# Group A's W_v product in three rounded passes, merged VectorE sums, input-gate tanh ahead of the root, and the last channel in two banks

## The chip, the cores and the metric

One Trainium2 chip, 8 cores. Each core computes one of the 8 sequences; the cores do not talk to each other. The metric is the time in device microseconds of the slowest core, as the median of several runs.

## The reference

For x of shape (8, 1024, 256), with xn the layer norm of x over its last axis (no scale or shift), the result is `x + hawk(xn) + ffn(xn)`.

```python
# hawk, H = 384
gate = xn @ Wg.T;  u = xn @ Wi.T
y  = causal_depthwise_conv(u, conv_w, taps=4) + conv_b
ig = sigmoid(y @ lru_Wi.T + lru_bi);  rg = sigmoid(y @ lru_Wg.T + lru_bg)
alpha = exp(-8 * softplus(lam) * rg);  beta = sqrt(1 - alpha**2 + 1e-6)
h[t] = alpha[t] * h[t-1] + (beta * ig * y)[t]
out1 = (gelu(gate) * h) @ Wo.T
# ffn, width 256
x_prev = xn shifted by one token
xr = mu_r * xn + (1 - mu_r) * x_prev;  xk = mu_k * xn + (1 - mu_k) * x_prev
out2 = sigmoid(xr @ W_r.T) * (relu(xk @ W_k.T)**2 @ W_v.T)
```

## The kernel before

A core handles its 1024 tokens as two groups, A and B, of 512 tokens. Channels lie on the 128 partitions and tokens along the free axis, so a product gives for each output channel block c a PSUM tile of 128x512, exactly one bank. Model width 256 is KD = 2 blocks, hidden width 384 is KH = 3. There are three PSUM tensors: psA and psB with 3 banks each, psC with 2. They are used again and again, and each reuse waits for the engine that empties the bank.

A product is made in one of two ways. `full_product` (L342) multiplies float32 operands as they are; the trace shows each such matmul as two records. `product` (L329) works on rounded operands of type float32r: the operand is split into a rounded part `_hi` and a rest `_lo`, and three passes are added up: w_hi with x_hi, w_lo with x_hi, w_hi with x_lo. The `_hi` part is a copy with rounding (`round_weight` L599 and `high` L705 on ScalarE), the `_lo` part a subtraction on VectorE (`split_weight` L815, `low` L881). Before, all products run rounded but four: W_k and W_r of group A and W_v of both groups run at full precision.

Each engine executes its own list in the order written, with semaphores between them. TensorE's list is at L568 to L595, with u, k, r, gate and input gate of A, u of B, recurrence gate and v of A, then gate, recurrence gate, input gate, k, r and v of B, and last the output products onto the PSUM tiles of v. v[A] lies in psC, v[B] in banks 0 and 1 of psA. `receptance_times_v` multiplies these tiles in place by (1 + tanh), the output product adds Wo's part onto them, and `finish` (L915) computes 0.5 times that plus x into `acc`, from where SyncE's queue writes it out. The last piece of group B (`end_parts`) is written out from ScalarE's queue.

```python
end_parts = [(0, slice(0, T)), (1, half_tokens[0]), (1, half_tokens[1])]
```

Both halves of channel block 1 of B wait for the same last matmul, as they share a bank.

SyncE issues the loads: x of A, W_i and the parameters (`par`), W_g, W_k, W_r, lru_Wi; after the first u, x of B; after k of A, lru_Wg and Wo; after the first input gate of A (`sp_eng.wait_ge(ig_ready[0], 1)`), W_v; then x transposed for A and B, which the last sum needs (`x_res`, in the buffers of `x_in`).

ScalarE also computes tanh, exp, sqrt, relu, square and gelu, which need different tables. `preload_table` (L713) puts a load where it is wanted: seven in all. For group B the order is three recurrence gates with their exp, tanh of input gates 0 and 1, the root table, three roots, relu and square of k, the gelu table, tanh of input gate 2, tanh of r, gelu, and three casts of z. VectorE computes the conv taps (`tap` L863), the mixes, the lows, products and scans (L1005 to L1009), z and the finishes.

Of the kernel before, what the change touches and what calls it, by code (L numbers as in the profile page):

```python
# [12 lines left out]
P = 128  # L13
# [47 lines left out]
def hawk_rwkv_block(nc: bass.Bass, x: bass.AP, x_t: bass.AP, weights: bass.AP, params: bass.AP, out_t: bass.AP, D, H):  # L61
# [11 lines left out]
    SPLIT = ("Wi", "Wg", "lru_Wi", "lru_Wg", "Wo", "W_k", "W_r")  # L73
# [8 lines left out]
    with ExitStack() as ctx:  # L82
# [21 lines left out]
        v_psum = [psC[:, :, :], psA[:, 0:KD, :]]  # L104

# [16 lines left out]
        xk = sb("xk", [P, KD, T])  # L122
        xr = sb("xr", [P, KD, T])
        xk_hi = sb("xk_hi", [P, KD, T], F32R)
        xr_hi = sb("xr_hi", [P, KD, T], F32R)
        xk_lo = sb("xk_lo", [P, KD, T], F32R)
        xr_lo = sb("xr_lo", [P, KD, T], F32R)
# [33 lines left out]
        z_lo = [zA_lo, y_lo]  # L161

# [14 lines left out]
        def whole(tile, name):  # L177
            _, k, n = WCOL[name]
            return tile[:, SCOL[name]:SCOL[name] + k * n]

# [24 lines left out]
        w_hi_ready = {n: sem(f"w_hi_ready_{n}") for n in SPLIT}  # L205
        w_lo_ready = {n: sem(f"w_lo_ready_{n}") for n in SPLIT}
# [24 lines left out]
        xk_hi_ready = sem("xk_hi_ready")  # L231
        xk_lo_ready = sem("xk_lo_ready")
        xr_hi_ready = sem("xr_hi_ready")
        xr_lo_ready = sem("xr_lo_ready")
# [6 lines left out]
        y_lo_ready = sems("y_lo_ready", KH)  # L241
        k_ready = sem("k_ready")
        k_taken = sem("k_taken")
        ksq_ready = sem("ksq_ready")
        gate_ready = sem("gate_ready")
# [13 lines left out]
        iyB_ready = sems("iyB_ready", KH)  # L259
# [21 lines left out]
        def _(sp_eng):  # L281
# [19 lines left out]
            load_weight("lru_Wg")  # L301
            load_weight("Wo")
            sp_eng.wait_ge(ig_ready[0], 1)
            load_weight("W_v")
# [10 lines left out]
            for n, (c, t) in enumerate(end_parts[:-1]):  # L315
# [5 lines left out]
        def _(pe):  # L321
# [89 lines left out]
            def project_k(g):  # L411
# [3 lines left out]
                else:  # L415
# [3 lines left out]
                    pe.wait_ge(xk_hi_ready, 1)  # L419
# [6 lines left out]
                else:  # L426
                    for c in range(KD):
                        last = product(k_psum[g][:, c, :], "W_k", c, xk_hi, xk_lo, xk_lo_ready if c == 0 else None, 1)
                last.then_inc(k_ready, 1)

            def project_r(g):
# [3 lines left out]
                else:  # L435
                    pe.wait_ge(ig_taken[0], 2)
                    pe.wait_ge(ig_taken[1], 2)
                    pe.wait_ge(w_lo_ready["W_r"], 1)
                    pe.wait_ge(xr_hi_ready, 1)
                pe.wait_ge(xr_ready, g + 1)  # L440
                for c in range(KD):
                    if g == A:
                        last = full_product(r_psum[:, c, :], "W_r", c, xr)
                    else:
                        last = product(r_psum[:, c, :], "W_r", c, xr_hi, xr_lo, xr_lo_ready if c == 0 else None, 1)
# [7 lines left out]
            def gate_product_as_y_comes(g, dst, name, ready):  # L453
# [29 lines left out]
                if g == A:  # L483
                    transpose_B()
                for c in range(KH):
# [112 lines left out]
        def _(act):  # L598
# [64 lines left out]
            def square_k(g):  # L663

                act.wait_ge(k_ready, g + 1)
                if g == B:
                    act.wait_ge(v_ready, 1)
# [477 lines left out]
```

## Time and profile before

| | us |
|---|---|
| median of three runs (lowest, highest) | 84.23 (84.15, 84.23) |
| profiled execution, its own time | 84.2 |
| its span on the slowest core, core 0 | 82.2 |
| spans of all cores | 81.3 to 82.2 |
| TensorE busy on core 0 | 76.2 (93% of the span) |
| VectorE busy | 70.9 (86%) |
| ScalarE busy | 58.9 (72%) |
| granted TensorE clock, core 0 | 1.000 of full speed throughout |

Times within an execution count from the start of the core's span. The span is from the first to the last instruction; about 2.0 us of the execution lie outside it. "Busy" of TensorE says only that matmuls were in flight, since they are pipelined: the start of one to the start of the next is its price in a row of them, not its duration. In the same way instructions of ScalarE and VectorE that follow each other directly overlap by some 0.1 us, so that the sum of their durations is a little more than the time that they take.

### The profile page before, as it was taken

To read this page: it belongs to the slowest core of one execution; us is meant where nothing else is said; L and a number is where in the kernel's file an instruction comes from. 1 tells how busy PE (TensorE), PEld (TensorE's weight loads), DVE (VectorE), ACT (ScalarE), POOL (GpSimd) and SP (SyncE) were. 2 spreads that over 40 slices of the span, in tenths; PEclk is the share of its full clock that TensorE was granted. 3 is DMA by queue.
4 is the path that set the end of the run, shared out by engine and by line. 5 is a ranking of instruction groups with operands and counts; after the bars stand their busy time and mean duration, and the time that the engine had idled before them with its cause. 6 is when DMAs were issued, how large, how long until landed. Compare 5 with 4: busy or idle time off the path is not lost.

```text
span 82.2 us, 1015 instructions; the slowest of 8 cores (81.3 to 82.2 us)
## 1 busy us (share of the span) xinstructions
PE 76.2 (93%) x334; PEld 58.3 (71%) x334; DVE 70.9 (86%) x109; ACT 58.9 (72%) x86; POOL 16.5 (20%) x50
## 2 busy tenths in 40 slices
PE   2968999999999999999999999999999999999930
PEld 2966997445888887888854888888888864786810
DVE  0257999998999997999999999999999984999950
ACT  6014997579789999499879999459899699626000
POOL 4003988784008940020000000000000000000000
PEclk9999999999999999999999999999999999999999
DMA  1933998849400006950000000000000000000093
GB/s 30 251 105 80 267 187 203 274 82 289 153 12 0 0 0 186 233 218 4 0 0 0 8 0 0 0 0 0 0 0 0 0 0 0 0 0 0 22 361 128
DMA packets 3140, 6.36 MB, mean 77 GB/s; under 512 B 448, under 2 KB 704, under 8 KB 3136
## 3 DMA queue, kind: packets, MB, share of 16 engines
q1 hardware_dynamic: 2992, 6.18, 27.5%
q10 hardware_dynamic: 144, 0.13, 0.5%
q8 instruction: 2, 0.03, 0.2%
q14 instruction: 2, 0.02, 0.1%
HBM read 5.26 MB, written 1.05 MB: 77 GB/s over the span
## 4 chain that ended last, share of the span: by engine, by line
PE 86%; DMA 5%; DVE 3%; ACT 1%; SPq 0%; DVEq 0%; issue 0%
PE psA L323 33%; PE psB L323 29%; PE psC L323 12%; DMA x_in<-x 5%; PE psA L533 5%; PE psC L533 5%; PE psC L365 1%; DVE stats L792 1%; DVE xn L812 1%; PE psB L356 1%; DVE acc L917 1%; ACT w_hi L606 1%; SPq L286 0%; DVEq L82 0%; ACT std L612 0%
## 5 line engine op out<-in xcount | busy, mean ns | idle before, releaser
L874 DVE SCALAR_TENSOR_TENSOR y<-psA,par,y 128x511 f32<-128x511 f32 (+2 forms) x18 | 12.5, 738 | 0.2
L715 ACT ACT_TABLE_LOAD x7 | 9.0, 1283 | 0.8 <-PEq L1137 0.7
L323 PE MATMUL psB<-y_hi,w_hi 128*128 128x512 f32 x18 | 7.0, 389 | 0.0
L323 PE MATMUL psB<-y_hi,w_lo 128*128 128x512 f32 x18 | 7.0, 389 | 0.0
L323 PE MATMUL psB<-ident 128*128 128x128 f32 x28 | 5.1, 355 | 1.5 <-POOL minus_half L1084 1.5
L792 DVE BATCH_NORM_STATS2 stats<-x_in 128x6 f32<-128x256 f32 x8 | 3.0, 417 | 3.6 <-DMA x_in<-x 3.6
L323 PEld LDWEIGHTS psB<-ident 128*128 128x128 f32 x28 | 4.8, 267 | 1.5 <-POOL minus_half L1084 1.5
L644 ACT ACTIVATE y<-psA,par 128x512 f32<-128x512 f32 x6 | 4.3, 777 | 1.6 <-DVE hb L890 1.1
L323 PE MATMUL psA<-y_hi,w_lo 128*128 128x512 f32 x18 | 5.4, 389 | 0.0
L323 PE MATMUL psA<-y_hi,w_hi 128*128 128x512 f32 x18 | 5.4, 389 | 0.0
L323 PE MATMUL psB<-y_lo,w_hi 128*128 128x512 f32 x18 | 5.1, 389 | 0.0
L692 ACT ACTIVATE alpha<-a,half_c 128x512 f32<-128x512 f32 x6 | 4.9, 818 | 0.2
L323 PE MATMUL psA<-xt_hi,w_hi 128*128 128x256 f32 (+1 forms) x18 | 4.5, 332 | 0.2 <-ACT w_hi L606 0.2
L323 PE MATMUL psA<-y_lo,w_hi 128*128 128x512 f32 x18 | 4.5, 395 | 0.0
L323 PE MATMUL psA<-xt_hi,w_lo 128*128 128x256 f32 (+1 forms) x18 | 4.1, 319 | 0.0
L612 ACT ACTIVATE std<-mean_var,eps_bias 128x2 f32<-128x2 f32 x2 | 0.6, 296 | 4.9 <-DVE mean_var L802 4.9
L883 DVE TENSOR_TENSOR y_lo<-y,y_hi 128x512 fp32r<-128x512 f32 x6 | 3.9, 687 | 0.1
L1007 DVE TENSOR_TENSOR_SCAN hb<-alpha,hb 128x512 f32<-128x512 f32 x3 | 3.9, 1285 | 0.1
L323 PEld LDWEIGHTS psB<-y_lo,w_hi 128*128 128x128 f32 x18 | 3.4, 188 | 0.7
L323 PEld LDWEIGHTS psA<-y_hi,w_hi 128*128 128x128 f32 x18 | 3.4, 188 | 0.7
L323 PEld LDWEIGHTS psA<-y_hi,w_lo 128*128 128x128 f32 x18 | 3.4, 188 | 0.7
L323 PEld LDWEIGHTS psB<-y_hi,w_lo 128*128 128x128 f32 x18 | 3.4, 188 | 0.7
(155 smaller groups left out, 209.3 us busy)
## 6 DMA issues: line engine op xcount, KB each, us to landing
x_in<-x SPq DMA_DIRECT2D x4, 256.0 KB, 4.0
x_in<-x_t SPq DMA_DIRECT2D x2, 512.0 KB, 5.4
z<-weights SPq DMA_DIRECT2D x2, 384.0 KB, 4.4
w_full<-weights SPq DMA_DIRECT2D x3, 256.0 KB, 5.1
out_t<-acc SPq DMA_DIRECT2D x3, 256.0 KB, 2.4
a<-weights SPq DMA_DIRECT2D x1, 576.0 KB, 7.3
hb<-weights SPq DMA_DIRECT2D x1, 576.0 KB, 6.0
w_full<-weights SPq DMA_DIRECT2D x1, 384.0 KB, 6.5
```

What stands on the lines that cost most here:

```text
L323: return nc.tensor.matmul(dst, lhs, rhs, start=start, stop=stop)
L356: last = nc.tensor.transpose(xt_psum[n][:, k, j * P:(j + 1) * P], xn[:, j, k * P:(k + 1) * P], ident[:, :])
L365: last = nc.tensor.transpose(xt_psum[2][:, k, j * P:(j + 1) * P], xn[:, j, k * P:(k + 1) * P], ident[:, :])
L533: return nc.tensor.matmul(v_psum[g][:, c, :], weight(tile, "Wo", k, c * P, (c + 1) * P), rhs[g][:, k, :], start=False, stop=stop, skip_gro ...
L606: nc.scalar.activation(whole(w_hi, name)[:, k * n:(k + 1) * n], raw[name][:, k * n:(k + 1) * n], ACT.Copy).then_inc(w_hi_ready[name], 1)
L644: nc.scalar.activation(y[:, c, :], u_psum[:, c, :], ACT.Identity, scale=pcol("conv_w", c * TAPS + HALO), bias=pcol("conv_b", c)).then_inc( ...
L692: nc.scalar.activation(alpha[g][:, c, :], a2[g][:, c, :], ACT.Exp, scale=half_c[:, c:c + 1], bias=half_c[:, c:c + 1]).then_inc(alpha_ready, 1)
L715: nc.scalar.activation(table_probe[:, 1 + n:2 + n], table_probe[:, 0:1], function)
L792: return V.bn_stats(stats[:, j, :], x_in[g][:, j, :])
L874: V.scalar_tensor_tensor(out=y[:, c, late:T], in0=u_psum[:, c, 0:T - late], scalar=pcol("conv_w", c * TAPS + n), in1=y[:, c, late:T], op0= ...
L883: V.tensor_tensor(y_lo[:, c, :], y[:, c, :], y_hi[:, c, :].bitcast(F32), ALU.subtract).then_inc(y_lo_ready[c], 1)
L1007: V.tensor_tensor_scan(hb[B][:, c, :], alpha[B][:, c, :], hb[B][:, c, :], hb[A][:, c, T - 1:T], ALU.mult, ALU.add).then_inc(hB_ready[c], 1)
```

## The change

1. W_v joins the rounded weights, and v of group A is computed by `product` from `ksq_hi` and `ksq_lo` (which lie in the buffers of z_hi and z_lo of A). W_v is loaded behind lru_Wg and ahead of Wo, and the wait for the first input gate goes, so that x transposed of A is issued directly behind. v of B stays at full precision.
2. On ScalarE the cast of W_k moves ahead of relu of k of A, a cast of ksq stands where it was, W_r and W_v are rounded in one instruction after x transposed of B is taken, and Wo's cast moves behind the gate of B.
3. On VectorE the splits of W_r and W_v are one instruction, just ahead of the taps of B; Wo's split moves behind z of A. xk and xr of B are rounded and subtracted in one instruction each, the three y_lo of B, the three squares of alpha and the three gated inputs of B in one each.
4. On ScalarE z_hi of A (formerly VectorE's) and tanh of input gate 2 of B come ahead of the root table; the relu and square of k of B stand between the roots.
5. r times v of B is done by channel block; the second block is spread over two PSUM banks by halves of tokens, its output product has 256-column matmuls, and each half is finished on its own. All outputs are issued by SyncE.

```diff
-            load_weight("Wo")
-            sp_eng.wait_ge(ig_ready[0], 1)
             load_weight("W_v")
+            load_weight("Wo")
...
-            for n, (c, t) in enumerate(end_parts[:-1]):
+            for n, (c, t) in enumerate(end_parts):
                 sp_eng.wait_ge(outB_ready, n + 1)
...
             def project_v_A():
-                pe.wait_ge(w_loaded["W_v"], 16)
+                pe.wait_ge(w_rv_lo_ready, 1)
...
-                pe.wait_ge(ksq_ready, 1)
+                pe.wait_ge(ksq_hi_ready, 1)
                 for c in range(KD):
-                    last = full_product(v_psum[A][:, c, :], "W_v", c, ksq)
+                    last = product(v_psum[A][:, c, :], "W_v", c, ksq_hi, ksq_lo, ksq_lo_ready if c == 0 else None, 1)
...
+        end_psum = [psA[:, 0, :], psA[:, 1, 0:HT], psA[:, 2, 0:HT]]
...
+            def project_out_B():
+                def high_passes(n, k):
+                    c, t = end_parts[n]
+                    onto(end_psum[n], B, c, t, w_hi, z_hi, k)
+                    onto(end_psum[n], B, c, t, w_lo, z_hi, k)
+                def low_passes(n):
+                    c, t = end_parts[n]
+                    for k in range(K_OUT):
+                        if n == 0:
+                            pe.wait_ge(zB_lo_ready[k], 1)
+                        e = onto(end_psum[n], B, c, t, w_hi, z_lo, k, stop=(k == K_OUT - 1))
+                    e.then_inc(oB_ready, 1)
+                pe.wait_ge(rv_ready, 2)
+                for k in range(K_OUT):
+                    pe.wait_ge(zB_hi_ready[k], 1)
+                    high_passes(0, k)
+                pe.wait_ge(rv_ready, 3)
+                for k in range(K_OUT):
+                    high_passes(1, k)
+                low_passes(0)
+                low_passes(1)
+                for k in range(K_OUT):
+                    high_passes(2, k)
+                low_passes(2)
```

ScalarE:

```diff
-            square_k(A)
+            round_weight("W_k")
+            square_k(A, slice(0, KD), 0)
...
             round_weight("lru_Wg")
-            round_weight("W_k")
+            act.wait_ge(ksq_ready, 1)
+            nc.scalar.activation(ksq_hi, ksq[:, :, :], ACT.Copy).then_inc(ksq_hi_ready, 1)
             gelu_gate_A()
             high(A, 2)
-            round_weight("W_r")
...
-            round_weight("Wo")
             take_xt_high_B()
...
             take_xt(2, slice(0, T))
+            nc.scalar.activation(span(w_hi, W_rv), raw_span(W_rv), ACT.Copy).then_inc(w_rv_hi_ready, 1)
...
             take_gate_B()
+            round_weight("Wo")
...
             tanh_input_gate(B, 1)
+            act.wait_ge(z_ready, 1)
+            nc.scalar.activation(z_hi[A][:, :, :], z[A][:, :, :], ACT.Copy).then_inc(z_hi_ready, 1)
+            tanh_input_gate(B, 2)
             preload_table(ACT.Sqrt, 5)
-            for c in range(KH):
-                beta(B, slice(c, c + 1)).then_inc(betaB_ready[c], 1)
-            square_k(B)
+            beta(B, slice(0, 1)).then_inc(betaB_ready[0], 1)
+            square_k(B, slice(0, 1), 1)
+            beta(B, slice(1, 2)).then_inc(betaB_ready[1], 1)
+            square_k(B, slice(1, 2), 2)
+            beta(B, slice(2, 3)).then_inc(betaB_ready[2], 1)
             preload_table(ACT.Gelu, 6)
-            tanh_input_gate(B, 2)
             tanh_receptance(B)
             gelu_gate_B()
...
-            nc.scalar.dma_start(out_groups[B][:, c, t], acc[B][:, c, t]).then_inc(out_stored, 16)
```

VectorE:

```diff
             split_weight("W_k")
-            split_weight("W_r")
-            split_weight("Wo")
+            split_ksq_A()
             split_xt_B()
             input_gated_A()
             difference(XT_B, T, T)
+            V.tensor_tensor(span(w_lo, W_rv), raw_span(W_rv), span(w_hi, W_rv).bitcast(F32), ALU.subtract
+                            ).then_inc(w_rv_lo_ready, 1)
...
-            square_alpha_B(0)
-            V.tensor_copy(z_hi[A][:, :, :], z[A][:, :, :]).then_inc(z_hi_ready, 1)
-            square_alpha_B(1)
-            square_alpha_B(2)
+            split_weight("Wo")
+            square_alpha_B()
+            input_gated_B()
...
-            receptance_times_v(B)
+            dve.wait_ge(gelu_ready, 1)
             for c in range(KH):
                 dve.wait_ge(hB_ready[c], 1)
-                dve.wait_ge(gelu_ready, 1)
                 V.tensor_tensor(z[B][:, c, :], z[B][:, c, :], hb[B][:, c, :], ALU.mult).then_inc(zB_ready[c], 1)
+                if c == 0:
+                    receptance_times_v_B(0)
+            receptance_times_v_B(1)
```

## Rows read from the trace of the kernel before

**Rows 1.** The chain that ended last, core 0: start us, us, what.

```profile
41.86 3.43 PE psC L323 x8
...
61.62 2.72 PE psA L323 x12
...
74.60 4.28 PE psA L533 x18
```

**Rows 2.** Timeline of TensorE, core 0: start us, us, engine, line, operation.

```profile
11.14 0.88 PE L323 MATMUL psA<-xt_hi,w_hi 128*128 128x256 f32 x6
...
27.01 0.84 PE L323 MATMUL psA<-y_hi,w_hi 128*128 128x512 f32 x3
```

**Rows 3.** Timeline of ScalarE, core 0; in brackets idle time before and its releaser.

```profile
24.00 0.61 ACT L601 ACTIVATE w_hi<-w_full 128x512 fp32r<-128x512 f32 x1
24.52 1.01 ACT L650 ACTIVATE z<-psC 128x1024 f32<-128x1024 f32 x1
...
25.90 0.63 ACT L711 ACTIVATE y_hi<-y 128x512 fp32r<-128x512 f32 x1
...
34.38 2.18 ACT L644 ACTIVATE y<-psA,par 128x512 f32<-128x512 f32 x3 [1.08 <-DVE hb L890]
```

**Rows 4.** Timelines of ScalarE and TensorE on core 5.

```profile
25.77 0.63 ACT L711 ACTIVATE y_hi<-y 128x512 fp32r<-128x512 f32 x1
...
26.56 0.86 PE L323 MATMUL psA<-y_hi,w_hi 128*128 128x512 f32 x3
```

**Rows 5.** Timeline of VectorE, core 0, 28 to 58 us.

```profile
28.44 2.30 DVE L817 TENSOR_TENSOR w_lo<-w_full,w_hi 128x512 fp32r<-128x512 f32 x3
...
35.53 6.25 DVE L874 SCALAR_TENSOR_TENSOR y<-psA,par,y 128x511 f32<-128x511 f32 x9
...
48.50 1.22 DVE L984 TENSOR_TENSOR xr_lo<-xr,xr_hi 128x1024 fp32r<-128x1024 f32 x1
...
55.92 1.76 DVE L992 TENSOR_TENSOR z<-z,hb 128x1536 f32<-128x1536 f32 x1
```

**Rows 6.** Timeline of ScalarE, core 0, 59 to 72 us.

```profile
59.62 0.69 ACT L681 ACTIVATE hb<-psB,half_bi 128x512 f32<-128x512 f32 x1 [0.41 <-PE psB L323]
...
61.73 1.94 ACT L702 ACTIVATE a<-a,beta_bias 128x512 f32<-128x512 f32 x3
64.38 0.60 ACT L670 ACTIVATE ksq<-psA 128x512 f32<-128x512 f32 x1 [0.71 <-PE psA L323]
...
66.81 1.28 ACT L715 ACT_TABLE_LOAD   x1
...
69.69 1.48 ACT L661 ACTIVATE z<-z 128x1536 f32<-128x1536 f32 x1
```

**Rows 7.** Timeline of VectorE, core 0, 66 to 80 us.

```profile
66.15 1.28 DVE L1007 TENSOR_TENSOR_SCAN hb<-alpha,hb 128x512 f32<-128x512 f32 x1
...
72.75 1.89 DVE L1013 TENSOR_TENSOR z<-z,hb 128x512 f32<-128x512 f32 x3
...
76.36 1.28 DVE L917 SCALAR_TENSOR_TENSOR acc<-psC,x_in 128x512 f32<-128x512 f32 x2
...
78.90 0.76 DVE L917 SCALAR_TENSOR_TENSOR acc<-psA,x_in 128x256 f32<-128x256 f32 x2 [0.38 <-PE psA L533]
```

**Rows 8.** DMA issues (size, us to landing), and SyncE's timeline.

```profile
hb<-weights SPq DMA_DIRECT2D x1, 576.0 KB, 6.0
...
par<-params SPq DMA_DIRECT2D x1, 14.0 KB, 5.2
...
17.30 13.27 SPq L283 DMA_DIRECT2D w_full<-weights  x2
```

**Rows 9.** Busy time by half-microsecond windows, core 0: last columns clock, DMA share, GB/s.

```profile
77.50:78.00 0.50, 0.50 (x3) 0.40 (x3) 0.32 (x2) 0.00 (x0) 0.00 (x0) 1.00 0.08 33
...
78.50:79.00 0.50, 0.36 (x2) 0.00 (x0) 0.12 (x2) 0.00 (x0) 0.00 (x0) 1.00 1.08 414
...
80.50:81.00 0.50, 0.00 (x0) 0.00 (x0) 0.00 (x0) 0.00 (x0) 0.00 (x0) 1.00 0.92 320
```

More of the change, by code:

```diff
@@ L72, in hawk_rwkv_block @@
     WCOL, WTOTAL = weight_columns(D, H)
-    SPLIT = ("Wi", "Wg", "lru_Wi", "lru_Wg", "Wo", "W_k", "W_r")
+    SPLIT = ("Wi", "Wg", "lru_Wi", "lru_Wg", "Wo", "W_k", "W_r", "W_v")
     SCOL, STOTAL = packed_columns(WCOL, SPLIT)
@@ L161, in hawk_rwkv_block @@
         z_lo = [zA_lo, y_lo]
+        ksq_hi = zA_hi[:, 0:KD, :]
+        ksq_lo = zA_lo[:, 0:KD, :]
         def flat(tile, lo, hi):
@@ L204, in hawk_rwkv_block @@
         w_loaded = {n: sem(f"w_loaded_{n}") for n in WCOL}
-        w_hi_ready = {n: sem(f"w_hi_ready_{n}") for n in SPLIT}
-        w_lo_ready = {n: sem(f"w_lo_ready_{n}") for n in SPLIT}
+        w_hi_ready = {n: sem(f"w_hi_ready_{n}") for n in SPLIT if n not in ("W_r", "W_v")}
+        w_lo_ready = {n: sem(f"w_lo_ready_{n}") for n in SPLIT if n not in ("W_r", "W_v")}
+        W_rv = ("W_r", "W_v")
+        w_rv_hi_ready = sem("w_rv_hi_ready")
+        w_rv_lo_ready = sem("w_rv_lo_ready")
         p_loaded = sem("p_loaded")
@@ L427, in project_k @@
                     for c in range(KD):
-                        last = product(k_psum[g][:, c, :], "W_k", c, xk_hi, xk_lo, xk_lo_ready if c == 0 else None, 1)
+                        last = product(k_psum[g][:, c, :], "W_k", c, xk_hi, xk_lo, mixed_lo_ready if c == 0 else None, 1)
                 last.then_inc(k_ready, 1)
@@ L444, in project_r @@
                     else:
-                        last = product(r_psum[:, c, :], "W_r", c, xr_hi, xr_lo, xr_lo_ready if c == 0 else None, 1)
+                        last = product(r_psum[:, c, :], "W_r", c, xr_hi, xr_lo)
                 last.then_inc(r_ready, 1)
@@ new lines, in _, with onto, project_out_A @@
+            K_OUT = WCOL["Wo"][1]
+            def onto(dst, g, c, t, tile, rhs, k, stop=False):
+                return nc.tensor.matmul(dst, weight(tile, "Wo", k, c * P, (c + 1) * P), rhs[g][:, k, t],
+                                        start=False, stop=stop, skip_group_check=True)
+            def project_out_A():
+                every = slice(0, T)
+                pe.wait_ge(rv_ready, 1)
+                pe.wait_ge(w_lo_ready["Wo"], 1)
+                pe.wait_ge(z_hi_ready, 1)
+                for c in range(KD):
+                    dst = v_psum[A][:, c, :]
+                    for k in range(K_OUT):
+                        onto(dst, A, c, every, w_hi, z_hi, k)
+                        onto(dst, A, c, every, w_lo, z_hi, k)
+                    if c == 0:
+                        pe.wait_ge(z_lo_ready, 1)
+                    for k in range(K_OUT):
+                        e = onto(dst, A, c, every, w_hi, z_lo, k, stop=(k == K_OUT - 1))
+                    e.then_inc(oA_ready, 1)
@@ L749, in _ @@
             take_xt(2, slice(0, T))
+            for name in W_rv:
+                act.wait_ge(w_loaded[name], 16)
+            nc.scalar.activation(span(w_hi, W_rv), raw_span(W_rv), ACT.Copy).then_inc(w_rv_hi_ready, 1)
             for c in range(KH):
```

180 lines of the change are left out of this document (82 added, 98 removed).

## The prediction, made before the changed kernel was run

> **What bounds the kernel now.** I read the chain that ended last first. From 8.4 us on it is TensorE without a gap, to its last matmul at 78.88; [rows 1] show three pieces of it. So until the last microseconds an edit counts only if it takes work from TensorE or makes it wait. After 78.88 (74.60 + 4.28) come two halves of the last sum on VectorE, an output DMA issued from ScalarE's queue at 79.7, and its way to memory. Second, TensorE's timeline for prices: 512-column matmuls of rounded operands start 0.227 us apart (three in 0.84 us, the last lasting 0.39), 256-column ones 0.12 us apart (six in 0.88, the last 0.28) [rows 2]. Third, the timelines of ScalarE and VectorE around each edit [rows 3, 5, 6, 7], since both are nearly full and hand TensorE its operands. Last, the DMA issues and windows over the tail [rows 8, 9].
>
> **First group's W_v product.** Before it is four matmuls of full precision in 3.43 us on the chain; a product of the same shape in three rounded passes is twelve in 2.72 us [rows 1]. It gains 0.71 us on TensorE's path, if its operands are there at 41.86.
>
> They are. W_v used to be issued behind the wait for the first input gate (the two loads in one row of [rows 8] end at 30.57); now it goes out at about 17.3, behind lru_Wg. ScalarE rounds W_r and W_v together once it has taken x^T of group B (one 128x1024 copy, about 1.0 us, in the 1.08 us in which it waited before it began y of B at 34.38 [rows 3]) and VectorE subtracts at about 35.4 (128x1024: 1.22 us [rows 5]), done at 36.6. ksq_hi is cast by 25 and ksq_lo subtracted by 31. All is hidden, with 5 us to spare. If the cover went, TensorE would wait for the split, which comes out of the 0.71.
>
> **What ScalarE's new cast costs in the middle.** ksq_hi (128x1024, about 0.95 us as issued) takes the place of the W_k cast (24.00 to 24.52, so 0.52 us, and now ahead of the first relu, where ScalarE waits for k anyway) just before gelu's first part at 24.52 [rows 3]. Queued behind it are both gelu parts, y_hi of channel 2, and xn of B. So y_hi[2], which ended at 25.90 + 0.63 = 26.53, ends at 26.53 + 0.43 = 26.96. TensorE's first matmul on it started at 27.01 [rows 2]. How much lead does it need? On core 5 y_hi[2] ended at 25.77 + 0.63 = 26.40 and the matmul started at 26.56 with hardly a delay [rows 4]: 0.16 us. So on core 0 it starts at about 27.11, a stall of 0.10 us. Bounds: none, if a lead of 0.05 suffices, and 0.43 us, on a core whose lead was only just enough, as core 5's. There part comes back: the transposes that follow waited for xn of B on core 5, and W_r's cast (0.52) is gone from ahead of xn, so xn is 0.09 us earlier than before. I take 0.10.
>
> **VectorE to the middle.** Removed: the splits of W_r and Wo from the three that took 2.30 us; added: ksq_lo (1.22) [rows 5]. With the third y_lo 0.45 later the sum is 0.45 - 1.6 + 1.15 = 0: x_lo of B starts where it did, when these three were done at 30.7. Added ahead of the taps at 35.53: 1.14 us for the joint split, less the 0.2 it idled, +0.96. Taken back by merging: three sums of 512 in a row take 1.89 us [rows 7], one of 1536 takes 1.76 [rows 5]; each instruction saved is worth about 0.07 us, because consecutive ones overlap: 0.27 us over the five low and high operations that become three. So VectorE is 0.7 us late from 50 us on, and z of A is ready at about 58.4 instead of 57.7 (55.92 + 1.76 [rows 5]). This is covered: TensorE comes to y of B at 48.7, and the taps now end at 35.53 + 6.25 + 0.96 = 42.7, with three casts behind them; the scaled scan has no other customer. The Trainium skill (VectorE: DVE Perf Modes, "The TRN2 errata") gives (N+151)/0.96 ns for one fp32 sum, so that a merged instruction would save 0.157 us. The single durations here agree with it (1.22 us at 1024, 1.76 at 1536 [rows 5]), the saving does not, since 1.89 against 1.76 for two instructions less is 0.07 each; by the page VectorE would be some 0.35 us further ahead, which changes no term below.
>
> **The last third, ScalarE.** Everything of TensorE is now 0.71 - 0.10 = 0.61 us earlier. tanh of B's input gate, channel 1, started at 59.62 [rows 6]: now 59.0. Then z_hi of A, moved here from VectorE: 128x1536, as gelu's 1.48 us [rows 6]; z of A has been ready since 58.4. Next tanh of channel 2: TensorE is done with it at 61.62 - 0.61 = 61.01 [rows 1], ScalarE at 60.97, so it starts at 61.06. From tanh to the first root takes 61.73 - 59.62 = 2.11 (table load in between): 63.17. From the first root to gelu's table load were 66.81 - 61.73 = 5.08 us, 0.71 of it a wait for k [rows 6]; k of B is now there at 63.73, when the first root ends, so 4.37 remain, in whatever order: table load at 67.5. From it to gelu were 69.69 - 66.81 = 2.88, less the tanh of channel 2 that stood there (0.6): gelu starts at 69.75 and ends at 71.23, against 71.17 before [rows 6]. TensorE's 0.6 us are eaten here by z_hi of A; the interleaving costs nothing else. v of B needs the second relu at 67.3 (ready 66.2) and the second square at 68.2 (ready 66.9).
>
> **The last third, VectorE.** Squares and gated inputs of B are one operation each; the gated one waits for all three tanh (61.75), ends at 63.5; z_lo of A follows to 65.15. Then three times product and scan, 1.93 us each (0.69 + 1.28 less overlap [rows 7]) to 71.0. z of channel 0 waits for gelu: 71.3, against 72.75 before. The order z0, r*v0, z1, z2, r*v1, three z_lo is eight operations at 0.60 (three take 1.89 [rows 7]): A's first finish starts at 71.3 + 4.8 = 76.1, against 76.36, and its DMA goes out with its end, 0.24 earlier: at 76.8, against 77.06.
>
> **The tail.** TensorE reaches group B's output product at 73.99 and no longer waits for z_hi (needed 74.8, ready 74.5). It has 9 matmuls of 512 columns and 18 of 256 where it had 18 of 512: 9 x 0.227 + 18 x 0.12 = 4.20 against 4.08, +0.12. Last matmul: 78.88 - 0.61 - 0.19 (waits and unevenness in the 4.28 of [rows 1]) + 0.12 = 78.2. Only one half of 0.42 us follows, as the first half, in its own bank, is finished while TensorE works: 78.63. VectorE's own queue gives 76.1 + 1.19 + 0.60 + 0.34 + 0.42 = 78.65. Against the second half's end at 78.90 + 0.76 = 79.66 [rows 7] this is 1.0 us earlier.
>
> But the 1.05 MB of output must also pass. At full rate they go at 414 GB/s [rows 9], 2.56 us. The first issue at 77.06 moved its first bytes at about 77.96 (33 GB/s in the window that ends at 78 is 0.04 us at full rate); now it is 77.96 - 0.24 = 77.72, + 2.56 = 80.28, where the last bytes before went by at about 80.98 (80.5 to 81 is the last busy window). The last issue alone would give 78.68 + (80.98 - 79.69) = 79.97. So the transfers end at 80.28: 0.70 us gained, and 0.3 us of the 1.0 turn into queueing. Bounds: 0.6 if bytes gap as before, 1.0 if they do not queue. Issuing the last one on SyncE costs nothing (its previous issue is 0.35 us earlier and takes 0.36).
>
> **Sum** against the profiled execution's own time, 84.20 us (span 82.2 and 2.0 around it; the median of the runs is 84.23, the same within 0.03): 84.20 - 0.70 = **83.5 us**. All cores lie within 0.9 us and get the same terms; core 0 stays the slowest.
>
> **Rivals.** (a) *TensorE alone sets the end* (chance 0.22): no stall in the middle, the outputs do not queue, so that 0.71 + 0.33 (one half less behind it) + 0.1 come through: 83.1. For it: VectorE's and TensorE's ends differ by only 0.02 in my sum. Against: 414 GB/s is a full queue. (b) *The stall at y_hi[2] or a late gelu costs 0.4 more* (0.14): 83.9. For it: core 5's lead was exhausted [rows 4], and the sequence on ScalarE starts with a landing, lru_Wg's, whose time is not fixed. (c) *Nothing comes of it* (0.05): both at once, 84.2. (d) *Slower, by the transfers* (0.06): lru_Wg now has W_v (256 KB), Wo and, because the wait for the input gate is gone, x^T of A (512 KB) behind it. Were they served side by side, it would land up to 768 KB / 414 GB/s = 1.9 us later, and all 1.9 would stand before y_hi[2]: 85.4; from 0.7 us on it decides. Against: the 14 KB of par, issued behind W_i, took 5.2 us, nearly as long as lru_Wg's 576 KB with 6.0 [rows 8]: it was served behind, not beside. The Trainium skill says so too (DMA: Bandwidth & Descriptors, "Queues, rings and completion order": descriptors are consumed in ring order). (e) *Slower, by ScalarE's order* (0.04): z_hi of A stands ahead of the last tanh and waits for z; were z of A later than 59.57 + 0.75 = 60.3, the root, gelu and the end would follow it one for one beyond the gain; at 61.0 the time is 84.9. z has 1.2 us of slack. The forecast itself keeps 0.49.
>
> **Numbers.** 83.5, its own range 83.3 to 83.7. The range of eight in ten goes from (a) to (b): 83.1 to 83.95. A measurement of this kernel tells about 0.2% (0.17 us) from no change. Faster 0.85 (forecast, a, b), within 0.2% 0.05 (c), slower 0.10 (d, e).
>
> **What would show it.** The chain still TensorE to about 78.2. W_v's product twelve matmuls in 2.72 us, and the gate of B starting 0.6 us earlier. y_hi[2] ending near 27.0 with a TensorE wait of 0.1 on it. Gelu of B ending within 0.2 of 71.2. A's first finish at 76.1. A last DMA issued on SyncE near 78.7 and the windows 78 to 80.3 full. Wrong it would be if y_hi[2] ended later than 27.4, if VectorE waited for z_hi or for gelu beyond 71.5, or if the last bytes went before 80.

## The result and the profile after

The changed kernel took 84.01 us as the median of 20 runs, the kernel before 84.12 beside it. In some executions of either kernel the cores of one die are granted less clock and take longer, and the ratio leaves these out: it is **0.9957, with a 95% interval of 0.9936 to 0.9978**, so 0.36 us faster (0.18 to 0.54). The kernel is faster, as forecast, but by half of the 0.70 us that the sum gave. 84.23 x 0.9957 = 83.87 lies inside the range of eight in ten (83.1 to 83.95) and outside the forecast's own (83.3 to 83.7). It is nearest to rival (b)'s 83.9, whose mechanism (0.4 us of stall at y_hi, or a late gelu) is not what the trace shows. The single profiled executions, 84.20 and 83.67, differ by 0.53.

The list of cores (span, mean granted TensorE clock) shows where to start:

```profile
core 0: 81.0 us, clock 1.000
core 1: 81.5 us, clock 1.000
...
core 3: 81.7 us, clock 0.991
core 4: 80.9 us, clock 1.000
core 5: 80.7 us, clock 0.999
```

Before, core 0 was the slowest with 82.2 and the median of the eight was 81.7. Now the median is 81.0, as much less as the forecast said, but the slowest is core 3 with 81.7 and only 0.5 faster. So two things are to be explained: what each core gained, and why the slowest gained less than the middle one. The rows below are of core 3; its first k product starts at 13.37 where core 0's started at 13.30, so its times compare with those of [rows 1 to 9] after 0.07 is taken off.

**The middle.** TensorE, ScalarE and VectorE from the timelines of core 3 (start, duration, engine, line, operation; in brackets idle time before and its releaser):

```profile
27.18 0.88 PE L337 MATMUL psA<-y_hi,w_hi 128*128 128x512 f32 x3
...
24.09 1.04 ACT L765 ACTIVATE zA_hi<-ksq 128x1024 fp32r<-128x1024 f32 x1
...
26.42 0.63 ACT L735 ACTIVATE y_hi<-y 128x512 fp32r<-128x512 f32 x1
...
35.80 1.24 DVE L1013 TENSOR_TENSOR w_lo<-w_full,w_hi 128x1024 fp32r<-128x1024 f32 x1
36.96 6.24 DVE L903 SCALAR_TENSOR_TENSOR y<-psA,par,y 128x511 f32<-128x511 f32 x9
...
57.25 1.76 DVE L1038 TENSOR_TENSOR z<-z,hb 128x1536 f32<-128x1536 f32 x1
```

y_hi of channel 2 ends at 26.42 + 0.63 = 27.05 on this core, where 26.96 was forecast, and the matmul that reads it starts at 27.18. z of A is ready at 59.01 instead of 58.4, since the taps start at 36.96 and not at 36.5.

**The chain that ended last**, core 3 (start, duration, what):

```profile
7.70 5.63 DMA w_full<-weights
...
41.95 2.72 PE psC L337 x12
...
54.87 4.09 PE psB L337 x18
58.98 0.69 ACT hb L705
59.67 1.38 ACT zA_hi L800
61.05 0.55 ACT hb L705
...
67.40 1.28 ACT L739
...
69.81 1.39 ACT z L687
...
71.83 0.69 DVE psA L949
...
76.12 0.67 DVE acc L963 x2
76.78 0.45 issue
77.23 1.38 DVE acc L963 x3
```

Two readings. The product of 3.43 us on full operands is the 2.72 us of twelve rounded matmuls, as forecast. And TensorE is on the chain only to 58.96: from there ScalarE and then VectorE carry it to the last sum, which ends at 78.61, 1.05 us before that of core 0 before (79.66 in [rows 7]). TensorE's last matmul ends at 77.63 + 0.52 = 78.15, and the last half of the sum (0.42 us) can only follow it. So TensorE's path would give 78.59 and VectorE's gives 78.61: the two end together.

**The same core in both kernels.** The 1.05 us compare two different cores. On core 0 the first k product started at 13.30 before, and the last sum ended at 79.66, 66.36 us later. Core 0 of the changed kernel, first k product and last sum:

```profile
12.80 1.45 PE L337 MATMUL psC<-mixed,w_full 128*128 128x512 f32 x3
...
76.49 1.38 DVE L963 SCALAR_TENSOR_TENSOR acc<-psA,x_in 128x512 f32<-128x512 f32 x3
```

That is 65.07 us, 1.29 less. Over the eight cores the median end of the last sum went from 79.27 to 78.04, 1.2 us earlier, where 1.0 was forecast. Core 3 takes 65.24 us for the same stretch, 0.17 more than core 0.

**The tail.** DMA issues (KB each, us from issue to landing), then the windows of core 3 (stretch, busy time of PE, PEld, DVE, ACT, POOL, then granted clock, share of the DMA engines busy, GB/s):

```profile
out_t<-acc SPq DMA_DIRECT2D x3, 256.0 KB, 2.9
```

```profile
77.50:78.00 0.50, 0.50 (x6) 0.44 (x4) 0.50 (x2) 0.00 (x0) 0.00 (x0) 1.00 0.80 315
78.00:78.50 0.50, 0.15 (x2) 0.00 (x0) 0.50 (x2) 0.00 (x0) 0.00 (x0) 1.00 1.02 393
78.50:79.00 0.50, 0.00 (x0) 0.00 (x0) 0.11 (x1) 0.00 (x0) 0.00 (x0) 1.00 1.06 406
79.00:79.50 0.50, 0.00 (x0) 0.00 (x0) 0.00 (x0) 0.00 (x0) 0.00 (x0) 1.00 1.10 262
79.50:80.00 0.50, 0.00 (x0) 0.00 (x0) 0.00 (x0) 0.00 (x0) 0.00 (x0) 1.00 1.00 363
80.00:80.50 0.50, 0.00 (x0) 0.00 (x0) 0.00 (x0) 0.00 (x0) 0.00 (x0) 0.70 0.96 326
80.50:81.00 0.50, 0.00 (x0) 0.00 (x0) 0.00 (x0) 0.00 (x0) 0.00 (x0) 0.50 0.11 33
```

The seven rates times 0.5 us add up to 1.05 MB: all of the output passes here. At the full rate of 414 GB/s the 315 of the first window are 0.38 us, so the bytes start at 77.62, and they end at about 80.55: 2.93 us, 358 GB/s on the mean, where 2.56 us were counted. The engines are busy all the while (share about 1.0), so this is no gap between transfers but a lower rate. What lowers it is not shown.

The mean of the whole output was below 414 GB/s before the change, too. These are the windows of core 0 before that stand between those of [rows 9]:

```profile
78.00:78.50 0.50, 0.50 (x4) 0.38 (x2) 0.50 (x1) 0.00 (x0) 0.00 (x0) 1.00 1.05 410
...
79.00:79.50 0.50, 0.00 (x0) 0.00 (x0) 0.50 (x2) 0.00 (x0) 0.00 (x0) 1.00 0.72 275
79.50:80.00 0.50, 0.00 (x0) 0.00 (x0) 0.15 (x1) 0.00 (x0) 0.00 (x0) 1.00 1.04 406
80.00:80.50 0.50, 0.00 (x0) 0.00 (x0) 0.00 (x0) 0.00 (x0) 0.00 (x0) 1.00 0.67 238
```

With those of [rows 9] the seven shares add up to 2.78 us of busy time for 1.05 MB, 377 GB/s. In the same count core 3 above has 3.03 us, 347 GB/s.

An output of 256 KB takes 2.9 us to land where it took 2.4 before. Over the eight cores the time from the end of the last sum to the end of the span was 2.36 to 2.73 us before (median 2.47) and is 2.79 to 3.49 now (median 3.03). So 0.56 us of what the last sum gained come back in the tail, where 0.3 was said. On the pair of slowest cores that is 1.05 - 0.56 = 0.49, on the middle cores 1.2 - 0.56, about the 0.7 of their spans. All outputs now go through SyncE's queue, but that by itself does not make the tail longer: in the experiment with x^T held back, which issues them in the same way, two cores with a granted clock of 0.902, on which the last sums lie further apart, had tails of 2.25 and 2.33.

**The stall** exists on one core. ScalarE, TensorE's weight load and its matmuls on core 1:

```profile
22.94 1.17 ACT L627 ACTIVATE w_hi<-hb 128x1152 fp32r<-128x1152 f32 x1 [0.68 <-DMA hb<-weights]
24.01 1.04 ACT L765 ACTIVATE zA_hi<-ksq 128x1024 fp32r<-128x1024 f32 x1
...
26.34 0.63 ACT L735 ACTIVATE y_hi<-y 128x512 fp32r<-128x512 f32 x1
...
27.02 0.53 PEld L337 LDWEIGHTS psA<-y_hi,w_hi 128*128 128x128 f32 x3 [0.47 <-ACT y_hi L735]
```

The matmul ahead started at 26.59 and this one at 27.02, 0.43 us apart where 0.227 is the beat: 0.20 us lost. It started 0.05 us after y_hi's end at 26.97, so a lead of 0.05 us suffices, not the 0.16 that core 5 seemed to show in [rows 4]. The other seven cores have a lead of 0.13 to 0.49 us and no stall. The forecast's premise, that ScalarE starts its sequence late because lru_Wg lands late, held in full on cores 1 and 3 alone. There lru_Wg landed 6.2 and 5.9 us after its issue; on the other six it was 4.0 to 5.6, and y_hi ended at 25.76 to 26.37. Core 3 began its first k product late, after a wait for W_k's landing:

```profile
13.37 1.98 PE L337 MATMUL psC<-mixed,w_full 128*128 128x512 f32 x4 [0.43 <-DMA w_full<-weights]
```

But that does not explain why the slowest core gained less. The slowest core before, core 0, began at 13.30; both were 0.4 to 0.5 us behind the median core of their kernel.

### The profile page after: what moved, and what is told of

Its sections match the earlier page's. It is cut to its first block, busy times and chain, and to the rows that moved or that the text cites. A ratio compares the mean times of both kernels' runs of the same rounds, so it can differ in the third digit from the quotient of the medians.

```text
span 81.7 us, 1040 instructions; the slowest of 8 cores (80.7 to 81.7 us)
## 1 busy us (share of the span) xinstructions
PE 75.6 (93%) x347; PEld 59.9 (73%) x347; DVE 71.0 (87%) x102; ACT 62.0 (76%) x88; POOL 17.0 (21%) x50
## 3 DMA queue, kind: packets, MB, share of 16 engines
HBM read 5.26 MB, written 1.05 MB: 77 GB/s over the span
## 4 chain that ended last, share of the span: by engine, by line
PE 56%; ACT 14%; DMA 14%; DVE 7%; issue 3%; SPq 1%; DVEq 0%
PE psB L337 23%; PE psA L337 20%; PE psC L337 11%; DMA z<-weights 7%; DMA w_full<-weights 7%; ACT L739 3%; DVE acc L963 3%; ACT a L726 2%; DVE y_lo L1061 2%; ACT z L687 2%; ACT zA_hi L800 2%; ACT hb L705 2%; DVE z L1055 2%; ACT ksq L694 1%; ACT acc L700 1%
## 5 line engine op out<-in xcount | busy, mean ns | idle before, releaser
L880 DVE SCALAR_TENSOR_TENSOR mixed<-mixed,par,xt 128x512 f32<-128x512 f32 x8 | 5.5, 746 | 0.1
L337 PE MATMUL psC<-mixed,w_full 128*128 128x512 f32 x8 | 3.7, 605 | 0.4 <-DMA w_full<-weights 0.4
L337 PEld LDWEIGHTS psB<-y_hi,w_hi 128*128 128x128 f32 x18 | 3.4, 188 | 0.7
```

What stands on the lines that cost most here:

```text
L337: return nc.tensor.matmul(dst, lhs, rhs, start=start, stop=stop)
L880: e = V.scalar_tensor_tensor(out=dst[:, k, :], in0=xr[:, k, :], scalar=pcol(mu, k), in1=xt[:, k, at:at + T], op0=ALU.mult, op1=ALU.add)
```

## The experiments

All ran on two chips of the kind that granted both kernels less clock: in most executions one die (four cores) at a mean of about 0.91 to 0.93 of full speed, the other at 0.933 or 0.966. As the slowest core then depends on which die got what, medians of whole executions mix levels. So beside them I compare the spans of single cores at the same mean granted clock, 0.926 to 0.934 in one column and 0.955 to 0.966 in the other. In the profiles looked at, the cores at 0.966 had lost their clock early and ended at full speed: core 5 of the changed kernel was granted 0.81 from 16 to 28 us and 1.00 from 32 us on. Medians, in us; in brackets how many core spans:

| kernel | median (before beside it) | cores at 0.93 | cores at 0.966 |
|---|---|---|---|
| before, first chip | 88.42, 88.73, 88.59 | 85.90 (107), 85.90 (93), 86.00 (93) | |
| before, second chip | 89.01 | | 83.50 (44) |
| changed kernel, twice | 88.12, 87.76 (88.42, 88.73) | 85.15, 85.30 | 82.90, 82.90 |
| ksq cast later, three times | 88.13, 87.97, 87.76 (88.42, 88.73, 88.59) | 85.50, 85.40, 85.40 | 83.10, 83.00, 83.10 |
| x^T held back | 88.15 (88.42) | 85.20 | |
| outputs of A early, twice | 87.58, 87.64 (88.42, 88.73) | 84.80, 84.70 | 82.75, 82.55 |
| lows of z on GpSimd, ksq cast later | 88.45 (88.73) | 85.80 | 83.60 |
| W_v rounded alone | 88.83 (88.59) | 85.10 | |
| last channel in one bank, second chip | 88.81 (89.01) | | 83.00 |
| old order on ScalarE and VectorE, second chip | 88.26 (89.01) | | 84.10 |

**The changed kernel itself**, without an edit, as the base for the others.

> The changed kernel once more, as the anchor of this group. Forecast theory: 0.7 us below the kernel before. The paired ratio measured first was 0.9957, 0.36 us. Theory L (a lead used up): the 0.3 us that are missing come from single cores on which lru_Wg lands late, so the profile shows the matmul on y_hi of channel 2 held up on one or two cores, by 0.1 to 0.4 us, and the executions scatter more than those of before. Theory N (the loads at the start): the missing part is the arrival of the first loads, which differs from execution to execution for both kernels; then a repeat may give anything from 0.994 to 0.998.

> The changed kernel again, since the first group ran on a chip that granted 0.92 to 0.97 of the clock on both kernels, where TensorE alone sets the end and no lead of ScalarE can be short. At a granted clock of 1.0: theory L (the lead of y_hi used up on some cores) 0.3 to 0.5 us below the kernel before, with one or two cores held up at the first matmul on y_hi of channel 2 in the profile. At 0.93 again: about 0.7 us below, as W_v's product gains 0.71/0.93.

Measured: 85.15 and 85.30 where the kernel before has 85.90 at the same clock, so 0.6 to 0.75 us faster per core. That is about the gain of the median core at full clock (0.7), and more than the 0.36 us of whole executions. The clock was shared out differently, too: the die with the lower clock was granted 0.922 on the mean with the changed kernel and 0.927 with the one before, the other die about 0.963 and 0.933. The first would cost time, and why the clocks moved is not shown.

**The cast of ksq moved out of y_hi's way.** If the stall at y_hi of channel 2 is what holds the slowest core back, this gives it back.

```diff
             round_weight("lru_Wg")
-            act.wait_ge(ksq_ready, 1)
-            nc.scalar.activation(ksq_hi, ksq[:, :, :], ACT.Copy).then_inc(ksq_hi_ready, 1)
             gelu_gate_A()
             high(A, 2)
...
+            act.wait_ge(ksq_ready, 1)
+            nc.scalar.activation(ksq_hi, ksq[:, :, :], ACT.Copy).then_inc(ksq_hi_ready, 1)
```

It now stands behind xn of B.

> The changed kernel with the cast of ksq of group A (128x1024, 0.95 us as issued) moved from ahead of gelu to behind the four xn of B, where ScalarE waited 0.66 us for the transposes. Theory L: y_hi of channel 2 ends 0.5 us or more ahead of its matmul on every core, and the time is 0.2 to 0.4 us below the changed kernel. Theory N: no core is slowed by that cast often enough, and the time is the changed kernel's within 0.1 us. ksq_lo is still subtracted by 31.5, 10 us ahead of its use, and x_hi of B may come up to 0.1 us later.

> The changed kernel with the cast of ksq of A behind the four xn of B. At a granted clock of 1.0, theory L: 0.2 to 0.4 us below the changed kernel of this group. Theory N (the missing part is the arrival of the first loads, the same for every kernel): within 0.1 us of it.

> The changed kernel with the cast of ksq of A behind the xn of B, a third time, for a granted clock of 1.0 (at 0.93 to 0.97 it was the changed kernel's within 0.1 us, as no lead was short there). At 1.0, theory L: 0.9 to 1.1 us below the kernel before at best and 0.2 to 0.4 us below the changed kernel; y_hi of channel 2 ends at least 0.5 us ahead of its matmul on all cores. Theory N: no different from the changed kernel, 0.3 to 0.6 us below before.

Measured: no gain in any of the three, rather 0.1 to 0.35 us more at equal clock; why more is not shown. The runs can't decide what they were made for. On these chips the granted clock is low at this point (0.81 on core 5), and TensorE comes to the matmul later: in the changed kernel on core 5, y_hi of channel 2 ended at 27.43 and its matmul started at 28.35, a lead of 0.9 us. What they do say is that where the lead is there, the cast's place ahead of gelu costs nothing. At full clock core 1 above is the only evidence, 0.20 us on one core of eight.

**The loads of x^T held back.** This takes back the larger part of what rival (d) is made of: the wait for the first input gate is put back, now ahead of x^T, so that its 512 KB do not stand behind lru_Wg. W_v and Wo still do.

```diff
             load_weight("Wo")
+            sp_eng.wait_ge(ig_ready[0], 1)
```

> The changed kernel with the wait for the first input gate put back ahead of the x^T loads, so that behind lru_Wg and W_v only Wo is in the queue, as before. If the 512 KB behind them delay lru_Wg (rival d of the prediction in a small form), lru_Wg's cast starts earlier here and the time falls by 0.1 to 0.4 us. If the queue is served in order, lru_Wg lands at the same time and the time is unchanged within 0.1 us. W_v and Wo are needed only at 33 and 52 us.

Measured: 0.9965 of before (0.9937 to 0.9993) and 85.20 at 0.93, the changed kernel's own value. lru_Wg landed 3.8 to 6.1 us after its issue on the eight cores here (median 4.7) and 3.8 to 6.2 in the changed kernel (4.6 in this group; 4.9 in the profile at full clock). In the kernel before, with 768 KB less behind it, the median was 5.9. Rival (d) is dead: what is queued behind this load doesn't delay it.

**Outputs of group A early.** To take the queue away from the tail, the two outputs of A (half of the bytes) are issued at about 53 us, right after r times v of A is made. What they then write is the tanh of r, not the sum; the sum itself is still computed, into another buffer. So group A's output is left out.

```diff
-                sp_eng.wait_ge(outA_ready, c + 1)
+                sp_eng.wait_ge(rv_ready, 1)
...
-                V.scalar_tensor_tensor(out=acc[g][:, c, t], in0=psum, scalar=0.5,
+                V.scalar_tensor_tensor(out=(hb[A] if g == A else acc[B])[:, c, t], in0=psum, scalar=0.5,
```

> The changed kernel with group A's two output DMAs (512 KB) issued as soon as r*v of A is done, at about 53 us; group A's last sum is still computed on VectorE but goes to another buffer, so group A's output is not the result: what is written for it is the tanh of r. Nothing else changes. The prediction says that the outputs of the changed kernel queue for 0.3 us at about 410 GB/s; then the time falls by 0.3 us. If the queue costs nothing and the end is the last sum and a fixed way to memory, the time is unchanged.

> The changed kernel with group A's two output DMAs issued at about 53 us (what is written for group A is the tanh of r, not the result; its last sum is still computed). In the first group, on the slower clock, it was 0.9892 of before where the kernel with the x^T loads held back was 0.9965. The queueing of the outputs, predicted at 0.3 us, should show again as 0.3 us or a little more against the changed kernel; if it was only that chip's, nothing.

Measured: 0.9892 (0.9862 to 0.9923) and 0.9904 (0.9864 to 0.9945) of before; at 0.93 it is 0.35 and 0.6 us below the changed kernel, at 0.966 0.15 and 0.35. The chain of the second run on core 0 (span 85.7) ends so:

```profile
83.02 0.42 DVE acc L963
```

From 83.44 to the end are 2.26 us, against 2.88 on core 1 of the changed kernel in the first group, whose chain ends with this row and whose span is 85.2:

```profile
81.90 0.42 DVE acc L963
```

The first of these cores was granted 0.916, the second 0.923. Over all sixteen cores of the two profiles of each kernel the median tail is 2.34 us against 2.94, also 0.6. So 0.35 to 0.6 us at the 0.93 clock, and 0.15 to 0.35 at 0.966, stand in the output queue. This is the term that the forecast had at 0.3. The experiment does not size it exactly, as it also takes away what queueing the kernel before had.

**Lows of z on GpSimd.** VectorE is last on the chain, so the lows of channels 0 and 1 of z of B go to GpSimd, with the late cast of above.

```diff
-            for c in range(KH):
+            for c in range(KH - 1, KH):
...
+            for c in range(KH - 1):
+                pool.wait_ge(zB_hi_ready[c], 1)
+                G.tensor_tensor(z_lo[B][:, c, :], z[B][:, c, :], z_hi[B][:, c, :].bitcast(F32), ALU.subtract
+                                ).then_inc(zB_lo_ready[c], 1)
```

> The kernel with the late cast, and the low parts of z of B for channel blocks 0 and 1 computed on GpSimd, which is idle by then, instead of VectorE; VectorE keeps block 2. VectorE's tail before group A's first sum gets 1.2 us shorter, so group A's outputs leave 0.7 to 1.2 us earlier and do not queue with group B's: 0.3 us below the kernel with the late cast, if a 128x512 subtraction on GpSimd takes no more than 1.7 us (the third is wanted 2 us after its z_hi). If it takes over 2.5 us, TensorE waits for it in the last product and the time rises by what is over.

Measured: 0.5 to 0.7 us slower than the changed kernel, and 0.4 (at 0.93) and 0.6 us (at 0.966) slower than the kernel with the late cast in the same group, which is its true base. The timelines of GpSimd and VectorE, core 5:

```profile
74.13 3.23 POOL L1146 TENSOR_TENSOR y_lo<-z,y_hi 128x512 fp32r<-128x512 f32 x2 [35.48 <-ACT y_hi L814]
...
73.84 2.38 DVE L1055 TENSOR_TENSOR z<-z,hb 128x512 f32<-128x512 f32 x2
```

The same two products on VectorE took 1.29 us in the changed kernel (core 5 there):

```profile
73.88 1.29 DVE L1055 TENSOR_TENSOR z<-z,hb 128x512 f32<-128x512 f32 x2
```

One subtraction on GpSimd takes 1.62 us, and while it runs VectorE's products of two SBUF operands take 1.1 us more. Of the 1.2 us that VectorE is rid of nothing is left: its first sum for A starts at 77.83, in the changed kernel at 77.49.

**W_v of A rounded, nothing else.** The kernel before with part 1 of the change, the split of W_v and ksq added where the engines have time, and its tail as it was.

```diff
-                    last = full_product(v_psum[A][:, c, :], "W_v", c, ksq)
+                    last = product(v_psum[A][:, c, :], "W_v", c, ksq_hi, ksq_lo, ksq_lo_ready if c == 0 else None, 1)
```

> The kernel before with the first part of the change alone: W_v of group A in three rounded passes (W_v loaded ahead of Wo, its cast and split, ksq_hi and ksq_lo, W_k's cast in the idle stretch, Wo's cast and split later), all else as before: separate sums, tanh of input gate 2 behind the roots, one bank at the end. At a clock of 0.93, where TensorE sets the end, 0.76 us below before, all of it W_v's product. At 1.0 TensorE comes 0.7 us earlier to the last product, but gelu and VectorE's sums are where they were or later (the split of W_v, 1.2 us, stands in VectorE's list), so little or nothing of it: 0 to 0.2 us below before, or 0.3 above. If it gives 0.7 at 1.0 too, the other parts of the change brought nothing.

Measured: 0.9978 of before (0.9943 to 1.0013), which is no difference, and yet 85.10 against 86.00 at 0.93. Both are true at once: 24 of its 96 core spans were granted only 0.896 to 0.921 and took 86.8 us; of the kernel before it were 11 of 128. Its chain on core 0 stays on TensorE to the end:

```profile
43.95 2.97 PE psC L327 x12
...
77.63 4.28 PE psA L537 x18
81.91 0.02 issue
81.94 0.42 DVE acc L924
```

So at this clock, where TensorE is slower and the other engines are not, the one product gives all of the change's gain. The rest of the change does bring the last sum forward: on core 0 it ends at 82.70 here and at 82.36 in the changed kernel (granted 0.925 and 0.923), on core 1 at 82.73 and 82.32. But the tails there are 2.40 and 2.57 us here and 2.54 and 2.88 in the changed kernel, so that a good part of it is lost again.

**The last channel in one bank**, its output product again 18 matmuls of 512 columns.

```diff
-        end_psum = [psA[:, 0, :], psA[:, 1, 0:HT], psA[:, 2, 0:HT]]
+        end_psum = [psA[:, 0, :], psA[:, 1, 0:HT], psA[:, 1, HT:T]]
```

> The changed kernel with the last part undone: channel block 1 of group B stays in one bank, its output product has nine 512-column matmuls, and both halves are finished after the last of them; r*v by block, the order of the passes otherwise as before the change, and all outputs on SyncE stay. By the prediction's terms TensorE's end comes 0.12 us earlier and the second half's last sum 0.34 us later behind it: 0.22 us slower than the changed kernel where TensorE sets the end (clock 0.93). If the two banks bring nothing because the outputs queue anyway, within 0.1 us of it.

Measured: 83.00 against the changed kernel's 82.90, though on another chip. The chain goes back to TensorE; core 5 of it, and below VectorE's timeline there:

```profile
75.35 4.09 PE psA L547 x18
...
79.47 0.42 DVE acc L959
```

```profile
79.47 0.76 DVE L959 SCALAR_TENSOR_TENSOR acc<-psA,x_in 128x256 f32<-128x256 f32 x2 [0.16 <-PE psA L547]
```

The last sum ends at 80.23; with two banks it ended at 78.69 + 1.38 = 80.07 on the same core. By that the second bank brings 0.16 us at the last sum and 0.1 at the end of the span, where 0.2 was expected at the lower clock. As no run has the changed kernel on this chip, a difference of this size is not shown to be the bank's.

**The old order on ScalarE and VectorE.** Four things go back to what they were before the change: tanh of input gate 2 stands behind the roots, relu and square of k stand behind the roots and no longer between them, z_hi of A is cast on VectorE, and squares and gated inputs of B are made by channel. Everything else is the changed kernel.

```diff
-            act.wait_ge(z_ready, 1)
-            nc.scalar.activation(z_hi[A][:, :, :], z[A][:, :, :], ACT.Copy).then_inc(z_hi_ready, 1)
-            tanh_input_gate(B, 2)
             preload_table(ACT.Sqrt, 5)
...
             preload_table(ACT.Gelu, 6)
+            tanh_input_gate(B, 2)
             tanh_receptance(B)
```

> The changed kernel with ScalarE's and VectorE's order on group B as before: tanh of input gate 2 behind the roots and squares, z_hi of A cast on VectorE, squares and gated inputs one by one. Where TensorE sets the end (clock 0.93) it hides all of it: within 0.1 us of the changed kernel. On cores at 0.966, where the changed kernel's chain ran over ScalarE and VectorE: by the prediction gelu ends about as late as with the old order (tanh of channel 2 moves, z_hi of A comes in its place), but VectorE gets the last gated input only after tanh 2 and finishes the last scan 1.4 us later than gelu would allow less what it saves, so the end comes 0.3 to 0.8 us later than the changed kernel's 82.9 us of span on those cores.

Measured: 84.10 at 0.966, 0.6 us slower than the kernel before on the same chip, 1.1 slower than the one-bank kernel on the same chip (83.00) and 1.2 slower than the changed kernel's 82.90. VectorE on core 5 of it, then of the changed kernel:

```profile
60.75 0.95 DVE L1038 CAST zA_hi<-z 128x1536 fp32r<-128x1536 f32 x1
...
72.27 1.28 DVE L1051 TENSOR_TENSOR_SCAN hb<-alpha,hb 128x512 f32<-128x512 f32 x1
...
79.46 1.34 DVE L960 SCALAR_TENSOR_TENSOR acc<-psA,x_in 128x512 f32<-128x512 f32 x3
```

```profile
71.19 1.28 DVE L1050 TENSOR_TENSOR_SCAN hb<-alpha,hb 128x512 f32<-128x512 f32 x1
...
78.69 1.38 DVE L963 SCALAR_TENSOR_TENSOR acc<-psA,x_in 128x512 f32<-128x512 f32 x3
```

The last scan starts 1.08 us later, the last sums 0.77. Between z of A (58.47) and the end of the last scan VectorE's timeline marks no wait. So it is VectorE's own work that is late here: 0.9 us of it is the cast of z_hi of A, and most of the rest is single instructions in place of merged ones. It waits for nothing on ScalarE, so the place of the tanh there and the squares between the roots are not shown to matter. At the higher clock VectorE's list sets the end and decides whether TensorE's 0.7 us arrive at all. On the slower die of this chip it does not: among the core spans granted 0.895 to 0.922 the median is 85.8, of the one-bank kernel 86.2, of the kernel before 86.9.

## Why the prediction came out as it did

**W_v's product, 0.71 us: right.** 3.43 became 2.72, and alone it gives all of the gain where TensorE is the bound.

**The stall at y_hi, 0.10 us: wrong in kind.** It isn't a term of every core. y_hi ended near where it was said on cores 1 and 3 (26.97 and 27.05, for 26.96) and 0.6 to 1.2 us earlier on the other six. The lead needed is 0.05 us and not 0.16. So seven cores lose nothing, and core 1, where lru_Wg's landing held ScalarE up, loses 0.20. The step had taken a start 0.16 us after y_hi on core 5 for the least lead there is; it was only a start that had come on the beat. Where there is no stall TensorE is even faster than that: on core 0 the transposes and the product behind them take 0.15 us less than before (0.87 and 6.17 us on the chain, for 0.96 and 6.23), so that with W_v's 0.71 it is 0.86 us ahead, where 0.61 was said.

**VectorE 0.7 late in the middle: right in effect.** z of A was ready at 59.01 and not at 58.4. ScalarE took it for z_hi at 59.57, so about 0.5 us of the forecast's 1.2 us of slack was left, and rival (e) did not come up.

**ScalarE's last third: right in its durations, on core 3 partly by luck in its times.** Table load for gelu at 67.40 (67.5), gelu's end at 71.19 (71.23), A's first finish at 76.04 (76.1), the last sum's end at 78.61 (78.65), the last matmul's at 78.15 (78.2). Core 3 had lost 0.17 us on its way there. Core 0, moved by 0.50 to the same start as before, ends its last sum at 78.37, 0.3 us earlier than said, and most of that is the stall that was not there. It was in the same forecast that TensorE and VectorE would end 0.02 apart in what they set; by the chain VectorE sets it. "The chain still TensorE to about 78.2" was wrong: it leaves TensorE at 58.96, and at 57.9 to 58.9 on the other cores. What the part of the change that relieves VectorE is worth was not weighed; without it (the last experiment) the kernel is slower than before at 0.966.

**The output queue, 0.3 us: the term that was mis-sized.** It measured 0.56. The sum took 414 GB/s, the fullest window of [rows 9], for the rate of the whole megabyte, and the same table had 320 beside it, in a window that it took for partly empty. By all of the windows before, the mean was 377 GB/s of busy time, which would have made 2.78 us in place of 2.56. The measured mean is 358 with the DMA engines busy throughout. 1.05 MB at 358 instead of 414 GB/s is 0.37 us more, of which the earlier start takes 0.1 back: the last bytes went at 80.55, not 80.28. The outputs of A sent early give 0.35 to 0.6 us at the 0.93 clock. With 0.3 the profiled pair would differ by 0.70 to 0.8; with what was measured, by 0.49, and it differs by 0.53. That the median core nevertheless gained the forecast's 0.7 is two errors that cancel: its last sum came 1.2 us earlier and not 1.0, and its tail grew by 0.56 and not 0.3.

**"All cores get the same terms; core 0 stays the slowest": wrong.** The median core gained 0.7, the slowest 0.5. In the 14 executions of the changed kernel behind the ratio the slowest core is one of seven different ones, and it lies 0.3 to 1.0 us over the median core (median 0.7). Of the kernel before one profile alone has the spans of its cores at full clock, with 0.5, so that this distance grew is not shown. In the two profiles core 3 lost 0.17 us against its fellows after its start and core 0 before nothing, and that is about what the slowest gained less. How the profiled pair's 0.5 and the 0.36 of all runs go together stays open (0.5 lies inside 0.18 to 0.54), and so does why the granted clocks of the dies changed with the shorter product.

**The rivals.** (a), TensorE alone sets the end, fell: the last sum did come 1.05 to 1.2 us earlier, but the outputs queue. (b) gave about the measured number by a mechanism that happened on one core, with half of its price. (c) fell at full clock: the interval excludes it. (d) and (e) did not happen, (d) by its own experiment.

## What to carry to other kernels

- When the last work gets shorter, the outputs behind it come closer together. Work out the tail by the mean rate of the whole output, not by its fullest window, and ask whether half of the bytes can leave earlier.
- A gain on the bounding engine comes through only if the next one has room. Look for the engine that will be last afterwards; here what stood in VectorE's list was worth 1.1 to 1.2 us where TensorE ended at full clock, and nothing on a die with a lower one.
- Do the sum for more than the slowest core, and compare a core with itself, from the same event on. Two different cores hid 0.2 us here, and made a forecast look exact that was off in two terms.

## What the runs showed of the hardware

- While all eight cores wrote 1.05 MB each at about the same time, core 3 moved 358 GB/s on the mean (262 to 406 in the full half microseconds) at a busy share near 1.0.
- A load of 576 KB (lru_Wg) landed after 3.8 to 6.3 us, no later with 768 KB more queued behind it (median 4.9 for 5.9).
- A matmul started 0.05 us after the end of the ScalarE instruction that released it (core 1 of the changed kernel).
- A subtraction of 128x512 on GpSimd took 1.62 us beside VectorE's products, and made two products on VectorE, with both operands in SBUF, 1.1 us longer (2.38 for 1.29). The Trainium skill (SBUF — State Buffer, "SBUF: two separate sides") says that such operations of the two engines share one pair of ports, and that the one that comes second is blocked for the whole of the other; that the products together stand still for a good part of a 1.62 us subtraction agrees with it.
- On the first chip the slower die was granted 0.927 with the kernel before (medians of three groups 0.927 to 0.928) and 0.922 with the changed one (0.917 to 0.926 over the ten runs with the shorter product). That the shorter product caused it is not shown.
